# The codes of the sort by source made on ScalarE, column by column, in a two-layer graph network

### What does this kernel compute?

```python
# layer 0
msgs = edge_val[:, None] * node_features[edge_src]
agg = jax.ops.segment_sum(msgs, edge_dst, num_segments=N_NODES)
gnn0 = jax.nn.relu(agg @ W + b)
# beside it: linear attention, q, k = elu + 1
attn = jnp.einsum('bhnd,bhde->bhne', q, context) * D_inv[..., None]
# layer 1, row = src, col = dst
e = h_l[row] + h_r[col]
m = jax.ops.segment_max(e, row, num_segments=n)
ex = jnp.exp(e - m[row])
denom = jax.ops.segment_sum(ex, row, num_segments=n)
out = jax.ops.segment_sum(att[:, :, None] * h[col], row, num_segments=n)
```

### What does the change do?

The two codes of an edge are kept as f32 in two arrays instead of f16 in one. The third step on DVE is gone. ScalarE takes its place: for each of the seven columns and each of the two codes it multiplies the 112 slots of the column by the code, which it reads as a scale per partition, and writes them side by side. The codes now lie column by column, so that TensorE reads 224 neighbouring f16 values for each matmul instead of 224 values that lie seven apart. The slot's one-hot, so far in one buffer, has two; they lie over arrays that are no longer in use.

```diff
+        slots_made = sem("slots_made")
...
-        slots_ = take(SLOTS_S * GS // 2).bitcast(F16).rearrange("p (n c) -> p n c", c=GS)
-        codes = [take(SLOTS_S * GS).bitcast(F16).rearrange("p (k n c) -> p k n c", k=2, c=GS) for _ in range(2)]
+        codes = [take(SLOTS_S * GS).bitcast(F16).rearrange("p (c k n) -> p c k n", c=GS, k=2) for _ in range(2)]
...
-        code_16 = eq_s[:, 0:2 * half_c].bitcast(F16).rearrange("p (k c) -> p k c", k=2)
+        code_f = [scan_s[:, 0:2 * half_c], eq_s[:, 0:2 * half_c]]
...
+        slots_ = [a[:, 0:SLOTS_S * GS // 2].bitcast(F16).rearrange("p (n c) -> p n c", c=GS) for a in (tot_s, base_s)]
...
+                def give_codes(sg):
+                    b = sg % 2
+                    act.wait_ge(slots_made, 2 * sg + 2)
+                    if sg >= 2:
+                        act.wait_ge(sort_ps, sg - 1)
+                    for c in range(GS):
+                        for k in range(2):
+                            at = sg * GS + c
+                            last = act.activation(codes[b][:, c, k, :], slots_[b][:, :, c], ACT.Copy,
+                                                  scale=code_f[k][:, at:at + 1])
+                    last.then_inc(sort_in, 1)
...
                     for u in range(U):
+                        o = sort_op(g, u)
+                        if o is not None and o % 3 == 1:
+                            give_codes(o // 3)
...
                     if step == 0:
                         if sg >= 2:
                             dve.wait_ge(sort_ps, sg - 1)
-                        V.add(dve.tensor_tensor(hot_pos[sg % 2], iota_c,
-                                                lane_16[:, at].unsqueeze(1).to_broadcast([P, P, GS]), ALU.is_equal))
+                        dve.tensor_tensor(hot_pos[sg % 2], iota_c, lane_16[:, at].unsqueeze(1).to_broadcast([P, P, GS]),
+                                          ALU.is_equal).then_inc(slots_made, 1)
                     elif step == 1:
-                        V.add(dve.tensor_tensor(slots_, iota_c[:, 0:SLOTS_S, :],
-                                                slot_16[:, at].unsqueeze(1).to_broadcast([P, SLOTS_S, GS]), ALU.is_equal))
-                    else:
-                        V.settle()
-                        dve.tensor_tensor(codes[sg % 2], slots_.unsqueeze(1).to_broadcast([P, 2, SLOTS_S, GS]),
-                                          code_16[:, :, at].unsqueeze(2).to_broadcast([P, 2, SLOTS_S, GS]), ALU.mult
-                                          ).then_inc(sort_in, 1)
+                        if sg >= 2:
+                            dve.wait_ge(sort_in, sg - 1)
+                        dve.tensor_tensor(slots_[sg % 2], iota_c[:, 0:SLOTS_S, :],
+                                          slot_16[:, at].unsqueeze(1).to_broadcast([P, SLOTS_S, GS]), ALU.is_equal
+                                          ).then_inc(slots_made, 1)
...
                         last = pe.matmul(bank(5, 2 * SLOTS_S), hot_pos[sg % 2][:, :, c],
-                                         codes[sg % 2].rearrange("p k n c -> p (k n) c")[:, :, c],
+                                         codes[sg % 2][:, c, :, :].rearrange("p k n -> p (k n)"),
```

More of the change, by code:

```diff
@@ L1044, in sort_keys @@
                         V.then(dve.tensor_tensor(slot_16, b, c, ALU.add))
-                        V.then(dve.memset(code_16, 0.0))
+                        for a in code_f:
+                            V.then(dve.memset(a, 0.0))
                     elif step == 2:
@@ L1049, in sort_keys @@
                         V.then(dve.tensor_scalar(c, a, 7, 7, ALU.bitwise_and, ALU.logical_shift_left))
-                        V.then(dve.tensor_copy(code_16[:, 0, 0:C], b[:, 0:C]))
+                        V.then(dve.tensor_copy(code_f[0][:, 0:C], b[:, 0:C]))
                     elif step == 3:
@@ L1054, in sort_keys @@
                         V.then(dve.tensor_tensor(a, b, c, ALU.add))
-                        V.then(dve.tensor_scalar(code_16[:, 1, 0:C], a[:, 0:C], 1.0, None, ALU.add))
+                        V.then(dve.tensor_scalar(code_f[1][:, 0:C], a[:, 0:C], 1.0, None, ALU.add))
                     else:
```

### What did one profiled run look like?

The page is one execution under the profiler, slowest core; times in us unless marked ns, Lnnn a source line. Parts: engine busy times, 40 slices in busy tenths (PEclk is TensorE's granted clock), DMA queues, the critical chain, the costliest instruction groups (busy, mean ns, idle before and its releaser), DMA issues. The chain is left out here.

```text
span 4474.6 us, 47823 instructions
## 1 busy us (share of the span) xinstructions
PE 2942.0 (66%) x13116; PEld 2127.4 (48%) x13117; DVE 2731.1 (61%) x6062; ACT 921.5 (21%) x2434; POOL 2282.1 (51%) x2134
## 2 busy tenths in 40 slices
PE   3466766599999832185745556656565645599986
PEld 2343343455555522163643434434443435599962
DVE  3446988688787764354644656656665666644436
ACT  5563000000000000020411111111111113333333
POOL 0256777666666502604007776777777740265520
PEclk7778888799899855595866777777777765699975
DMA  3452333232222220152113333333333364122224
GB/s 119 142 163 85 88 87 88 83 85 86 84 85 85 76 40 29 60 177 82 51 17 89 92 94 89 91 94 93 94 90 95 92 107 137 58 71 71 72 85 123
DMA packets 239656, 396.99 MB, mean 89 GB/s; under 512 B 48701, under 2 KB 168672, under 8 KB 239298
## 3 DMA queue, kind: packets, MB, share of 16 engines
q0 software_dynamic: 100512, 274.53, 22.3%
q1 hardware_dynamic: 138914, 119.74, 8.8%
HBM read 316.22 MB, written 77.91 MB: 88 GB/s over the span
## 5 line engine op out<-in xcount | busy, mean ns | idle before, releaser
L651 POOL DMA_INDIRECT arena<-h_table,arena x1712 | 1866.7, 1090 | 830.2 <-issue 481.8
L665 DVE TENSOR_TENSOR arena<-arena,ps 128x260 f32 (+1 forms) x1712 | 719.8, 420 | 800.2 <-remote 313.0
L2007 PE MATMUL ps<-arena 128*128 128x260 f32 x1760 | 608.8, 494 | 269.6 <-DVE arena L1948 120.0
L1305 PE MATMUL ps<-arena 128*128 128x256 f32 x1664 | 543.8, 445 | 222.7 <-DVE arena L665 100.9
L2007 PEld LDWEIGHTS ps<-arena 128*128 128x128 f32 x1760 | 393.4, 242 | 393.9 <-issue 236.6
L1305 PEld LDWEIGHTS ps<-arena 128*128 128x128 f32 x1664 | 333.8, 220 | 383.7 <-issue 211.5
L1230 PE MATMUL ps<-arena 128*128 128x224 f16 x784 | 294.0, 528 | 52.2 <-DVE arena L1073 51.4
L1989 PE MATMUL ps<-arena 128*128 x880 | 126.3, 189 | 258.4 <-issue 155.6
L974 DVE TENSOR_SCALAR arena<-arena 128x128 f32<-128x128 f32 x832 | 287.4, 346 | 0.4
L1948 DVE TENSOR_TENSOR arena<-arena 128x1024 f32<-128x1024 f32 x220 | 268.0, 1218 | 0.0
L2340 POOL DMA_INDIRECT arena<-xn_table,arena x114 | 124.6, 1093 | 251.3 <-POOLq L2071 215.1
(11 more groups left out here) (507 smaller groups left out, 4751.2 us busy)
## 6 DMA issues: line engine op xcount, KB each, us to landing
arena<-h_table,arena POOLq DMA_INDIRECT x1712
arena<-in_L_ffn_w SPq DMA_DIRECT2D x32, 512.0 KB, 7.6
slot_rows<-arena SPq DMA_DIRECT2D x1, 14976.0 KB
arena<-slot_rows SPq DMA_DIRECT2D x25, 512.0 KB
slot_out<-arena SPq DMA_DIRECT2D x22, 512.0 KB
arena<-y_rows SPq DMA_DIRECT2D x12, 896.0 KB
h_table<-arena SPq DMA_DIRECT2D x7, 924.0 KB, 4.2
h_table<-arena SPq DMA_DIRECT2D x7, 896.0 KB, 4.1
```

What stands on the lines that cost most here:

```text
L651: pool.indirect_dma_start(slot[:, 0:width], None, table, bass.IndirectOffsetOnAxis(ap=idx, axis=0)).then_inc(done, 16)
L665: dve.tensor_tensor(to, to, bank(b, width), ALU.add).then_inc(gnn_add, 1)
L1305: pe.matmul(bank(n % V0_BANKS, D), hot_w[:, g % 2, u, :], rows[:, n % RING, :], start=True, stop=True).then_inc(gnn_ps, 1)
L2007: pe.matmul(bank(4 + u % GNN1_BANKS, ACC_W), hot[:, b, u, :], rows[:, r, u, 0:ACC_W], start=True, stop=True).then_inc(gnn_ps, 1)
```

### How long did it take before?

| what | value |
|---|---|
| time, median of 3 (lowest, highest) | 4476.32 us (4463.1, 4485.78) |
| profiled execution, its span | 4476.38 us, 4474.6 us |
| PE, DVE, ACT, POOL busy | 66%, 61%, 21%, 51% |
| the sort's third step on DVE (L1073) | 112 times, 1.086 us, from 881.0 to 1544.7 us |
| the sort's matmuls (L1230) | 784 times, 0.528 us, from 882.2 to 1547.9 us |
| mean granted TensorE clock | 0.771 of full speed |

### Did it help?

Change in run time: +2.3%.

The change makes the kernel slower: 4578.68 us median (4573.4 to 4586.96) against 4477.18 us (4463.1 to 4485.78) for eight executions of each, a ratio of 1.023 with a 95% interval from 1.0214 to 1.0246. The profiled execution has a span of 4573.7 us, 99.1 us more than before.

What follows compares the result with a forecast made beforehand. TensorE's turn was taken to set the sort's pace: 4.8 us a group alone, 5.35 with the longer handover, instead of 5.9. Saving 0.55 to 0.6 us for each of 112 groups, 65 us, gave 4411 us, range 4370 to 4462.

Steps and rivals of the forecast that it cites:

- TensorE's turn as the pace-setter: In the sort beside the first layer's gathers, TensorE, busy 91.29 of 100 us, was taken to set the pace.
- TensorE's gain: Seven sort matmuls per group, read without a stride, take 1.51 us instead of 2.63: 1.1 us of TensorE time less.
- The size of ScalarE's batch: Fourteen ScalarE operations per group, 0.27 us apart, take about 3.8 us and fit in a group with 0.5 us of old work.
- The handover: TensorE waits in order for codes taking 3.8 instead of 1.1 us; some gain goes back, leaving 5.35 us a group.
- a chain of visit matmul, DVE, fourteen ScalarE operations and sort matmuls: Strongest way to slower: it closes in every group, about 7.1 us instead of 5.9, giving 4610 us; slower had 0.08.

### Why was the prediction wrong?

The main cause of the 101 us: the codes of each group now come from fourteen ScalarE operations that take 5.1 us after the slot's one-hot, where DVE's product took 1.09 us, and TensorE comes for them at the old place and stands still, with all that is behind it. Its wait before the sort matmuls rose from 52.2 to 218.1 us over the stretch of the sort, which took 762 instead of 668 us. Moving those matmuls two visits later, with the same ScalarE work, brought the changed kernel from 1.023 to 0.9975 of the kernel before; making ScalarE's batch shorter (3.85 us, with a constant in place of the scale from memory), at the old place, took 70 us off the stretch.

**What bounds the kernel there.** The forecast took TensorE's turn as the pace-setter, since it was busy 91 of 100 us. That held for the kernel before. It did not hold after the change, and this is the first step that failed: TensorE's busy time fell to 70 of 100 us and the stretch grew, so the busy share had stopped being the limit.

**TensorE's gain.** Forecast: 1.1 us per group from reading without a stride. Measured: the sort matmuls fell from 294.0 to 133.1 us, 1.44 us per group; a group took 0.85 to 1.5 us instead of 2.63. The term was right in kind and too small. It compared 2.63 us at a granted clock of 0.91 with 1.51 us of a group that stood at 0.50; at a granted clock of 1.00 seven matmuls without a stride took 0.85 us, which would make it about 1.8 us (an estimate from these rows). The 1.44 us are an average over both levels of the clock. The Trainium skill, "SBUF — State Buffer", section "Door 1: The DMA port swizzle", says that SBUF has lines of 16 bytes, that full speed needs two accesses or more to the same line, and that a stride of 8 bf16 elements is still free. The first agrees with the trace in direction, for elements 14 bytes apart mostly fall on a new line each time. The last does not: at 7 f16 elements apart a matmul took 0.375 us, against 0.12 us side by side at full clock, so the measurement decides.

**The size of ScalarE's batch.** Forecast: 0.27 us from start to start, 3.8 us for fourteen. Measured: 0.36 us and 5.14 us. This term was mis-sized. The scale from memory was allowed for (it adds 0.09 us: 4.01 us for a batch that reads without a stride), but the operation it was compared with, which takes a bias from memory and not a scale, read neighbouring values, and the stride of seven adds 0.08 us more: with a constant scale and the stride a batch took 3.85 us. The Trainium skill, "ScalarE: Activation LUTs", section "What ACT_TABLE_LOAD costs", gives 186 ns plus 0.833 ns for each element of a row, and about 93 ns for each operand read from a [128,1] pointer, that is, one value per partition from memory; for 112 elements and one pointer that is an estimate of 372 ns. The trace agrees where the read has no stride (373 ns), and has 455 ns where it has.

**The handover.** Forecast: TensorE's wait would give back only "some of the gain", 5.35 us a group. This step failed, and it decided the direction. Measured: 6.80 us a group. The forecast had named the other outcome, a chain of visit matmul, DVE, fourteen ScalarE operations and sort matmuls that closes in every group at 7.1 us, 4610 us in all, and had given slower 8 in 100. The waits show that chain, but not in every group: TensorE stood idle before the sort matmuls 73 times in 112 groups. That its 4610 us come within 31 us of the measured time is luck. Its four terms, 0.55, 1.0, 3.9 and 1.5 us, add up to 6.95 and not to 7.1, and with the batch at its measured 5.1 us they would give 8.2 us a group; the batch counted too short made up for a chain counted too often. Even so it should have had more weight: the program's order gives TensorE's sort matmuls three or four visits after the slot's one-hot (three in 96 of the 112 groups), about 5 us at the pace hoped for, while the addition, the one-hot and the batch need 0.42 + 0.62 + 5.1 = 6.1 us. That order has no slack for it.

**What followed from the wait.** TensorE's granted clock fell from 0.91 to 0.74 in the stretch, and the visit's matmul went from 420 to 476 ns, 39 us in all; with the other matmuls beside the sort's it is 64 us. This was not forecast. With the same work, the sort matmuls one visit later had 0.84, and two visits later 0.87, where the visit's matmul took 438 ns. TensorE's waits before them were 3.0 us long on average in the changed kernel, 2.1 and 1.7 us in these two runs, so the lower clock came with the long waits. A group of sort matmuls right after such a wait stood at 0.50 (1248.44 us, after 3.25 us), one without a wait at 1.00 (1241.93 us). The Trainium skill, "TensorE: Matmul & The Clock Gate", section "HAM oscillation — how this bites in real kernels", tells of such drops where TensorE pauses again and again, and the trace agrees: 0.74 with 73 waits of 3.0 us. How much of the 101 us the clock alone is worth no run isolated.

**What stays open.** With both kernels at the later place the change still costs 0.9 per cent (0.9975 against 0.9882). There ScalarE is busy 610 of 661 us and TensorE only 461. That ScalarE's amount of work sets this rest is possible but not shown: its 610 us are less than the 616 us that the stretch of the kernel before took with its matmuls at the later place, and TensorE still waits 136.5 us for codes. The later place also has a price of its own: TensorE waits 51 us there before matmuls of the attention, before which it had no wait in the changed kernel. And half of what the later place gave is no merit of the change: the kernel before, with its sort matmuls two visits later and nothing else, took 0.9882 of its time.

### What carries over to other kernels?

Work moved to an idle engine is judged by the time from its input to its output against the room that the program's order leaves the reader, before it is judged by busy shares: here 5.1 us in place of 1.1 us outweighed 161 us saved on the busiest engine. When such a handover gets longer, move the reader in the same change, one visit at a time, and run the old kernel with the same move as a control. Price an operation by a row with the same stride and the same kind of scale; each of the two was worth almost half of the cheapest operation here. Look also at the granted clock of both rows before you subtract one from the other.

### What did the runs show of the hardware?

- DVE writes of f16 with a large step between consecutive elements are very slow: the one-hot of 784 elements went from 0.62 to 3.68 us (4.7 ns an element) when written 224 bytes apart, and the product of 1568 from 1.09 to 7.63 us (4.9 ns an element) when written 448 bytes apart.
- While such a DVE operation ran, a GpSimd gather beside it did not get done: 7.62 us beside 7.63 us of DVE, where the next ones, beside other work, took 0.95 to 1.15 us. In the run with the 3.68 us one-hot the gathers' mean rose from 1.02 to 1.66 us.
- TensorE pays for a stride on the moving side: seven matmuls of 224 f16 columns took 2.63 us with the columns' elements seven apart and 0.85 us side by side at full clock, 1.5 us at a granted clock of 0.50, right after a pause. The weight loads, whose stride of seven was left, kept their 0.13 us.
